# Issuing nine input transfers one at a time, in a kernel of two fused convolution blocks

## The chip, the cores and the metric

The kernel runs on one core of a Trainium2 chip. The metric is the device time of one execution in microseconds, and the figure for a kernel is the median of several runs. Where a number comes from the trace, it is of one further execution that the hardware profiler recorded.

## The reference, cut to what matters

Two blocks follow each other on x of shape (16, 32, 32, 32), fp32. The first mixes 16 expert filters for each image (the weights of the mix come from the image's channel means), convolves, scales channels and then pixels by gates, and adds x. The second is two 3x3 convolutions with weights rounded to 255 levels, each followed by a batch norm and a clipped rounding, and a rounded residual.

```python
p = jnp.mean(x, axis=(2, 3))
h = jax.nn.relu(_bn(p @ rw1.T, rbn1_g, rbn1_b))
g = jax.nn.sigmoid(_bn(h @ rw2.T, rbn2_g, rbn2_b))
rweights = jax.nn.softmax(g @ rw3.T + rb3, axis=1)
w = jnp.einsum('be,eoihw->boihw', rweights, experts)
out = lax.conv_general_dilated(x.reshape(1, B * I, H, W), w.reshape(B * O, I, K, K), ..., feature_group_count=B)
...                                  # channel gate cw
out = out * cw[:, :, None, None]
sp = jnp.concatenate([mean over channels of out, max over channels of out], axis=1)
sw = jax.nn.sigmoid(_bn(7x7 convolution of sp with sa_w, ...))
x = out * sw + x                     # end of block 1: here x is read a second time

out = _pact(_bn(_conv3x3(x, _wquant(w1)), g1, b1, m1, v1), a1)
out = _pact(_bn(_conv3x3(out, _wquant(w2)), g2, b2, m2, v2), a2)
y = _requant(out, s3) + _requant(x, s3)
return _pact(y, a3)
```

## The kernel before, in words

The 16 images are worked on in two units (`u` = 0 and 1) of eight. Each engine has its own program, written out by hand in the order in which it runs; semaphores join them. There is no scheduler: what stands first in an engine's function is issued first.

**x is loaded twice.** `xa` holds it as four groups of four images, 128 partitions of 1024 elements; the first convolution and the means read it. `xb` is the second layout, the one in which the result of the first convolution stands (a quarter of the partitions for each half image and image pair): eight transfers, four for each unit, each to 32 partitions. It is read only where block 1 ends, by the additions `y = conv + xb` (GpSimd L316 for images 0 and 1 of a unit, VectorE `add_x` for the other two), which wait until `xb_in[u]` stands at 64, that is until all four transfers of the unit have landed.

**SyncE (SP) issues the loads** at lines 239 to 257 in this order: `xa` groups 0 and 1, the experts `ex`, `xa` groups 2 and 3, the four transfers of the second block's weights (`w_raw`, `w_cols`; semaphore `w_in`), `band` (the 7x7 filter as band matrices; semaphore `band_in`), then the eight of `xb`. Nothing waits between them. Behind them on the same queue stand the waits for results and the stores of the upper image halves; GpSimd stores the lower halves. ScalarE issues the small parameters.

**TensorE (PE)** runs, in order: products on an empty tile that fill its idle time (`keep_warm`, L874); the routing of unit 0 in small products (L698 to L718); the mixing of the experts (`route_mix`, L730); then the first convolution of unit 0 (`first_product`, L749), nine filter taps of 16 products, with the routing steps of unit 1 between the taps: `route_hidden(1)` after tap 1, `route_gate(1)` after tap 3, `route_logits(1)` (L711) after tap 4, `route_spread(1)` (L718) after tap 6, `route_mix(1)` after tap 7. The convolution of unit 1, the gates, the second block's convolutions (L761, then L773) follow. An fp32 product stands in the trace as two weight loads and two matmuls, so a tap is 32 rows of each.

**VectorE** does the routing's arithmetic of unit 1 (L500 to L521), then `weight_scales` (L537 on; it waits for `w_in` at 64), the mixed filters' left taps, then the weights' integers, `band_mean` (waits for `band_in`), and later the gates.

Of the kernel before, what the change touches and what calls it, by code (L numbers as in the profile page):

```python
# [60 lines left out]
def build(nc, x, experts, w_rows, w_turned, params, band_rows, out):  # L61
# [6 lines left out]
    with ExitStack() as ctx:  # L68
# [6 lines left out]
        def sem(name):  # L75
            return ctx.enter_context(nc.semaphore(name))
# [82 lines left out]
        xb_in = [sem(f"xb_in{u}") for u in range(UNITS)]  # L159
        ex_in, par_in, ident_in, band_in, w_in = sem("ex_in"), sem("par_in"), sem("ident_in"), sem("band_in"), sem("w_in")  # L160
# [29 lines left out]
        def quad(i):  # L190
            return slice(C * i, C * (i + 1))
# [47 lines left out]
        @block.sync  # L239
        def _(sp):  # L240
            def load_group(g):
                sp.dma_start(xa[:, g, :], x_a[g]).then_inc(x_in[g], 16)

            load_group(0)
            load_group(1)
            sp.dma_start(ex[:, :, :].rearrange("p k f -> p (k f)"), experts).then_inc(ex_in, 16)
            load_group(2)
            load_group(3)
            for i in range(2):
                for dst, src in ((w_raw, w_rows), (w_cols, w_turned)):  # L250
                    four = bass.AP(src.tensor, i * C * C * TAPS, [[0, Q], [C * TAPS, C], [1, C * TAPS]])
                    sp.dma_start(dst[:, i, :], four).then_inc(w_in, 16)
            sp.dma_start(band[:, :, :, :].rearrange("p a u c -> p (a u c)"), band_rows).then_inc(band_in, 16)
            for u in range(UNITS):
                for h in range(2):
                    for s in range(2):
                        sp.dma_start(xb[quad(2 * h + s), u, :, :], x_b[u, h, s]).then_inc(xb_in[u], 16)

            for u in range(UNITS):
                for r in range(Q):  # L260
                    sp.wait_ge(res_ok, Q * u + r + 1)
                    for s in range(2):
                        sp.dma_start(out_b[u, r, 0, s], conv[quad(s), u, r, :]).then_inc(out_done, 16)
            sp.wait_ge(out_done, 16 * UNITS * Q * 2)
            sp.wait_ge(low_done, 16 * UNITS * Q * 2)
# [754 lines left out]
```

## Time and profile before

| | |
|---|---|
| runs | 123.42, 121.65, 123.56 us; median 123.42 |
| profiled execution | 122.36 us, of which the span (first to last instruction) is 120.3 us |
| mean granted TensorE clock | 0.952 |
| busy, share of the span | PE 77%, PE weight loads 41%, DVE 47%, ACT 30%, POOL 22% |
| chain that ended last, by engine | PE 73%, issue 12%, POOL 5%, ACT 4%, DVE 4% |
| instructions on PE | 2021 matmuls, 2021 weight loads |
| moved by DMA | 8.33 MB in 4129 packets |

The chain that ended last is followed back from the last instruction; its largest lines are the first convolution (L749, 18%), the filling products on `conv_ps` (L874, 11%) and the second block's products (L761, 8% on one tile). "Issue" is time in which the engine waited for nothing that the profile shows. In the 40 slices of the span (3.0 us each) the DMA engines are busy in the first ten and in the last five, and almost idle between. The queue `q1` is the one SP's transfers run on, `q10` ScalarE's, `q0` GpSimd's; `q8` and `q14` are marked "instruction".

### The profile page before, as it was taken

What the parts mean: (1) busy time and instruction counts of PE and PEld (TensorE: products, weight loads), DVE (VectorE), ACT (ScalarE), POOL (GpSimd) and SP (SyncE); (2) the same over time, 40 slices, a digit from 0 to 9 for tenths busy, and PEclk for the clock granted to TensorE, in tenths of its full rate; (3) what the DMA queues carried; (4) which work ended last, traced back from release to release, by engine and by line L of the source; (5) the groups of instructions that cost most, each with busy time, mean ns of one, the idle gap of its engine ahead of it and who ended that gap; (6) DMA issues with size and microseconds to landing.
All of it is one profiled execution on the core that took longest, in us unless ns stands there. A gap on an engine that the chain in (4) does not pass through costs nothing.

```text
span 120.3 us, 4451 instructions
## 1 busy us (share of the span) xinstructions
PE 92.8 (77%) x2021; PEld 48.9 (41%) x2021; DVE 56.1 (47%) x146; ACT 36.3 (30%) x85; POOL 26.4 (22%) x52
## 2 busy tenths in 40 slices
PE   6999999419997999988998999797999864451000
PEld 2343843101373454455434556232678753240000
DVE  1373380101359638483398522059720909806910
ACT  4225571101029280223904001101700404406640
POOL 4072000000020061000088000062700000600990
PEclk9999999995999999999999999999999999999655
DMA  2994999932000000000000000000000000420583
GB/s 63 396 422 161 244 187 173 197 89 61 1 8 0 8 0 5 0 0 5 0 0 5 0 5 0 0 5 0 5 0 5 5 5 0 109 76 0 166 264 94
DMA packets 4129, 8.33 MB, mean 69 GB/s; under 512 B 784, under 2 KB 1552, under 8 KB 4112
## 3 DMA queue, kind: packets, MB, share of 16 engines
q1 hardware_dynamic: 3312, 6.82, 21.5%
q0 software_dynamic: 512, 1.05, 3.0%
q8 instruction: 15, 0.25, 0.8%
q10 hardware_dynamic: 288, 0.20, 0.6%
q14 instruction: 2, 0.02, 0.0%
HBM read 5.96 MB, written 2.10 MB: 67 GB/s over the span
## 4 chain that ended last, share of the span: by engine, by line
PE 73%; issue 12%; POOL 5%; ACT 4%; DVE 4%; POOLq 0%
PE conv_ps L749 18%; PE conv_ps L874 11%; PE conv_ps L761 8%; PE gate_ps L874 6%; PE turn_ps L761 5%; POOL out L325 5%; PE turn_ps L730 4%; PE conv_ps L773 4%; PE turn_ps L833 4%; PE turn_ps L773 3%; PE misc_ps L846 3%; PE turn_ps L868 2%; PE gate_ps L761 2%; ACT levels L404 1%; DVE mixed L527 1%
## 5 line engine op out<-in xcount | busy, mean ns | idle before, releaser
L749 PE MATMUL conv_ps<-xa,mixed 32*32 32x496 f32 (+3 forms) x576 | 22.8, 615 | 4.6 <-issue 4.4
L874 PE MATMUL conv_ps<-idle 128*128 128x512 f16 x52 | 15.3, 440 | 1.2 <-DVE idle L471 1.2
L325 POOL DMA_DIRECT2D out<-conv x16 | 8.3, 527 | 22.7 <-ACT conv L409 22.7
L587 DVE TENSOR_REDUCE stats<-turn_ps 128x16 f32<-128x512 f32 x16 | 10.0, 684 | 5.7 <-PE turn_ps L833 5.7
L749 PEld LDWEIGHTS conv_ps<-xa,mixed 32*32 32x32 f32 x576 | 7.5, 106 | 12.0 <-issue 10.2
L316 POOL TENSOR_TENSOR y<-conv,xb 128x512 f32<-128x512 f32 x4 | 5.5, 1390 | 27.3 <-DVE conv L601 27.3
L761 PE MATMUL conv_ps<-y,w_int 32*32 32x496 f32 (+3 forms) x288 | 10.0, 580 | 0.5 <-issue 0.5
L761 PE MATMUL turn_ps<-y,w_int 32*32 32x496 f32 (+3 forms) x144 | 9.5, 579 | 0.8 <-issue 0.8
L761 PE MATMUL misc_ps<-y,w_int 32*32 32x496 f32 (+3 forms) x72 | 9.5, 580 | 0.0
L761 PE MATMUL gate_ps<-y,w_int 32*32 32x496 f32 (+3 forms) x72 | 9.5, 580 | 0.0
L773 PE MATMUL turn_ps<-qa,w_mat 32*32 32x496 f16 (+3 forms) x144 | 5.0, 373 | 5.1 <-issue 5.1
L874 PE MATMUL gate_ps<-idle 128*128 128x512 f16 x35 | 8.2, 380 | 0.0
L874 PEld LDWEIGHTS conv_ps<-idle 128*128 128x128 f16 x52 | 5.1, 111 | 7.3 <-issue 3.3
L409 ACT ACTIVATE conv<-total,out_step 128x512 f32<-128x512 uint8 x8 | 5.6, 719 | 2.8 <-DVE total L639 2.8
L617 DVE TENSOR_SCALAR levels<-turn_ps,bn_scale,bn_bias 128x512 uint8<-128x512 f32 x2 | 1.6, 810 | 10.0 <-PE turn_ps L761 5.5
L761 PEld LDWEIGHTS conv_ps<-y,w_int 32*32 32x32 f32 x288 | 4.6, 103 | 4.0 <-issue 2.1
L319 POOL TENSOR_SCALAR xb<-y,out_ninv 128x512 f32<-128x512 f32 x8 | 5.4, 696 | 3.0 <-DVE y L606 3.0
L773 PE MATMUL conv_ps<-qa,w_mat 32*32 32x496 f16 (+3 forms) x288 | 4.8, 372 | 1.6 <-issue 1.6
L761 PEld LDWEIGHTS turn_ps<-y,w_int 32*32 32x32 f32 x144 | 4.9, 103 | 2.8 <-issue 2.0
L773 PEld LDWEIGHTS turn_ps<-qa,w_mat 32*32 32x32 f16 x144 | 3.3, 88 | 6.3 <-issue 6.2
L291 POOL TENSOR_TENSOR bn_scale<-bn_scale,w_scale 128x2 f32<-128x2 f32 x1 | 0.2, 196 | 24.2 <-DVE inv_diag L541 24.2
L639 DVE TENSOR_TENSOR total<-ratio,xb 128x512 uint8<-128x512 f32 x8 | 5.3, 687 | 0.0
(132 smaller groups left out, 148.8 us busy)
## 6 DMA issues: line engine op xcount, KB each, us to landing
xa<-in_x SPq DMA_DIRECT2D x4, 512.0 KB, 6.3
xb<-in_x SPq DMA_DIRECT2D x8, 256.0 KB, 10.8
out<-conv SPq DMA_DIRECT2D x16, 64.0 KB, 2.0
out<-conv POOLq DMA_DIRECT2D x16, 64.0 KB, 2.1
ex<-in_experts SPq DMA_DIRECT2D x1, 576.0 KB, 6.4
band<-in_band_rows SPq DMA_DIRECT2D x1, 384.0 KB, 15.6
w_raw<-in_w_rows SPq DMA_DIRECT2D x2, 144.0 KB
w_cols<-in_w_turned SPq DMA_DIRECT2D x2, 144.0 KB
```

The costliest lines, as they stand in the source:

```text
L316: nc.gpsimd.tensor_tensor(y_inner(u, r), conv[:, u, r, :], xb[:, u, r, :], ALU.add).then_inc(y_pool, 1)
L319: nc.gpsimd.tensor_scalar(xb[:, u, r, :], y_inner(u, r), out_ninv[:, 0:1], MAGIC, ALU.mult, ALU.add)\
L325: pool.dma_start(out_b[u, r, 1, s], conv[quad(2 + s), u, r, :]).then_inc(low_done, 16)
L409: nc.scalar.activation(conv[:, u, r, :], total[:, u, r, :], ACT.Copy, scale=out_step[:, 0:1]).then_inc(res_ok, 1)
L587: ins = nc.vector.tensor_reduce(dst, pixels, AX.X, op)
L639: nc.vector.tensor_tensor(total[:, u, r, :], ratio[:, u, r, :], xb[:, u, r, :], ALU.subtract).then_inc(total_ok, 1)
L730: mm = nc.tensor.matmul(turn_ps[0:3 * C, 256 * a + 64 * k:256 * a + 64 * (k + 1)], ex[:, k, 3 * C * a:3 * C * (a + 1)], route_mat[:, u, :, ...
L749: return nc.tensor.matmul(dst, mixed[quad(row), u, a, b, s::2], src[:, rows + top:rows + low, left + b - 1:right + b - 1], start=start, st ...
L761: return nc.tensor.matmul(dst, w_int[quad(row), 0, C * (3 * a + b):C * (3 * a + b + 1)], src[:, a + top:a + low, left + b - 1:right + b - ...
L773: return nc.tensor.matmul(dst, w2_mat[quad(row), term, C * (3 * a + b):C * (3 * a + b + 1)], src[:, rows + top:rows + low, left + b - 1:ri ...
L833: mm = nc.tensor.transpose(turn_ps[:, at:at + P], conv[:, u, r, P * k:P * (k + 1)], ident)
L874: nc.tensor.matmul(ps, idle[:, 0:P], idle[:, :], start=True, stop=True)
```

## The change

SP waits for the four weight transfers before it issues `band`, for `band` before the first of `xb`, and for each `xb` transfer before the next. No other engine's program is touched, and the order of the transfers stays as it was.

```diff
                     sp.dma_start(dst[:, i, :], four).then_inc(w_in, 16)
+
+            sp.wait_ge(w_in, 16 * 4)
             sp.dma_start(band[:, :, :, :].rearrange("p a u c -> p (a u c)"), band_rows).then_inc(band_in, 16)
+            sp.wait_ge(band_in, 16)
             for u in range(UNITS):
                 for h in range(2):
                     for s in range(2):
                         sp.dma_start(xb[quad(2 * h + s), u, :, :], x_b[u, h, s]).then_inc(xb_in[u], 16)
+                        sp.wait_ge(xb_in[u], 16 * (2 * h + s + 1))
```

## Rows read from the trace of the kernel before

**Rows 1.** Chain of waits in order of time: start us, us, what

```profile
22.29 4.44 issue
...
95.69 1.57 issue
...
106.84 1.74 issue
```

**Rows 2.** Timeline of PE, 14 to 34 us: start, length, line, operation, count, idle before

```profile
16.72 2.35 PE L749 MATMUL conv_ps<-xa,mixed 32*32 32x512 f32 x64 [0.15 <-ACT mixed L355]
...
26.73 1.89 PE L749 MATMUL conv_ps<-xa,mixed 32*32 32x465 f32 x17 [4.44 <-issue]
...
28.70 3.06 PE L749 MATMUL conv_ps<-xa,mixed 32*32 32x496 f32 x64
...
32.00 1.12 PE L749 MATMUL conv_ps<-xa,mixed 32*32 32x465 f32 x32
```

**Rows 3.** Windows, busy us (x instructions) per engine, PEclk, DMA share, GB/s

```profile
0.00:16.85 16.85, 15.52 (x91) 7.18 (x105) 7.25 (x38) 7.68 (x22) 4.34 (x18) 1.00 0.80 250
0.00:22.29 22.29, 20.96 (x222) 9.23 (x222) 8.73 (x43) 9.10 (x27) 4.34 (x18) 1.00 0.87 230
26.73:33.90 7.17, 7.17 (x127) 2.61 (x128) 2.24 (x10) 0.36 (x2) 0.00 (x0) 0.76 0.14 33
33.90:41.20 7.30, 6.57 (x134) 3.45 (x138) 5.04 (x16) 3.77 (x13) 0.62 (x3) 1.00 0.01 3
41.20:46.00 4.80, 4.80 (x137) 2.53 (x137) 2.47 (x8) 2.92 (x5) 2.20 (x3) 1.00 0.00 0
97.26:101.12 3.86, 2.22 (x128) 1.63 (x127) 1.93 (x4) 1.45 (x2) 0.00 (x0) 1.00 0.02 4
...
104.85:108.58 3.73, 1.99 (x130) 1.55 (x130) 0.00 (x0) 0.00 (x0) 0.62 (x2) 1.00 0.33 92
```

**Rows 4.** Page, DMA queues of the whole span: packets, MB, share of 16 engines

```profile
q8 instruction: 15, 0.25, 0.8%
```

**Rows 5.** DMA queues, 16.75 to 24 us: the only queue with packets

```profile
q1 hardware_dynamic: 742, 1.33, 107.5%
```

**Rows 6.** DMA queues, 24.00 to 24.25 us

```profile
q8 instruction: 1, 0.02, 33.0%
```

**Rows 7.** DMA, 97.25 to 99.75 us, 40 slices of 0.0625 us; one packet

```profile
GB/s 0 0 0 0 0 0 0 0 0 0 0 0 0 0 0 0 0 0 262 0 0 0 0 0 0 0 0 0 0 0 0 0 0 0 0 0 0 0 0 0
```

**Rows 8.** Page, TensorE clock granted in 40 slices of 3.0 us

```profile
PEclk9999999995999999999999999999999999999655
```

**Rows 9.** Timeline of DVE, 20 to 34 us

```profile
22.08 0.19 DVE L501 RECIPROCAL r_gate<-r_exp 32x8 f32<-32x8 f32 x1
...
29.58 0.28 DVE L511 TENSOR_SCALAR r_wgt<-r_num,r_inv 8x128 f32<-8x128 f32 x1
...
32.45 0.75 DVE L537 TENSOR_REDUCE w_max<-w_raw 128x2 f32<-128x576 f32 x1
```

**Rows 10.** DMA, 9 to 12 us, 40 slices of 0.075 us

```profile
GB/s 546 328 437 437 328 492 219 328 140 101 147 131 92 108 77 108 108 61 123 92 92 123 61 123 92 92 123 61 123 77 108 133 174 164 61 123 133 92 205 61
```

**Rows 11.** DMA, 12.25 to 24 us

```profile
DMA packets 1334, 2.33 MB, mean 199 GB/s; under 512 B 120, under 2 KB 418, under 8 KB 1334
```

**Rows 12.** Page, DMA issues: queue, count, KB each, median us from issue to landing

```profile
xb<-in_x SPq DMA_DIRECT2D x8, 256.0 KB, 10.8
out<-conv SPq DMA_DIRECT2D x16, 64.0 KB, 2.0
...
w_raw<-in_w_rows SPq DMA_DIRECT2D x2, 144.0 KB
```

**Rows 13.** Instructions on the tile xb, last line: transfers from issue to landing

```profile
DMA to landing us min/median/max: 6.0/10.8/16.7
```

**Rows 14.** Timeline of POOL, 55 to 82 us

```profile
59.87 2.98 POOL L316 TENSOR_TENSOR y<-conv,xb 128x512 f32<-128x512 f32 x2 [14.37 <-DVE conv L601]
...
79.19 2.50 POOL L316 TENSOR_TENSOR y<-conv,xb 128x512 f32<-128x512 f32 x2 [12.90 <-DVE conv L601]
```

## The prediction

> **What bounds the kernel now.** The chain of waits comes first, since it says which work ended last. From the first convolution to the last (L749 to L773) it runs mostly over PE, so what PE loses there is lost at the end too. The pieces to look for are those marked issue, in which PE stands although nothing in the profile holds it. There are five long ones: 4.44 us at 22.29 us, in the first convolution, and four of 1.57 to 1.74 us between 95.69 and 108.58 us [rows 1]. The windows tell what the late ones are. From the resumption at 97.26 to that at 101.12 us PE does 128 matmuls and 127 weight loads, and from 104.85 to 108.58 us 130 of each [rows 3]: a stop after each 256 instructions or so. The queue `q8`, marked instruction, brings 15 packets with 0.25 MB in the whole span [rows 4], one for about each such piece of PE's 2021 matmuls and 2021 weight loads. So I read the stops as PE waiting for its next piece of program. The third view, the DMA of 97.25 to 99.75 us, shows the packet some 1.1 us after PE enters a new piece (slice 19 of 40, 98.4 us) [rows 7], and the piece fetched by it is there when PE resumes at 101.12: **3.7 to 3.9 us from entering a piece until the next but one can run**, in which stores at a DMA share of 0.33 make no difference (3.73 us) [rows 3].
>
> The 4.44 us stop is of the same kind, but its packet was late. PE had done 222 + 222 instructions at 22.29 us; 256 fewer, 188, had been done by 16.8 us (91 + 105 in the window to 16.85) [rows 3]. By the late stretch the packet should have started near 17.9 us and its piece have been ready by 16.8 + 3.9 = 20.7, 1.6 us before PE needed it. But from 16.75 to 24 us `q1` alone has packets, 742 of them, and keeps the 16 DMA engines full (107.5%) [rows 5]; the first `q8` packet of the span starts between 24.00 and 24.25 us [rows 6], more than 7 us after the piece was entered. What fills the engines there are weights, `band` and the eight `xb`, and none of them is needed before 32 us [rows 9, 14].
>
> **The change, term by term.** Nine transfers that stood in the queue together now go singly: behind the weights at most one is under way.
>
> *The stop.* PE goes on at 22.29 instead of 26.73 us: **4.44 us** [rows 1].
>
> *The clock.* After the stop PE ran at 0.5 of the clock (1.2 instead of 2.4 GHz) for about one slice of 3 us [rows 8]. At the full level 64 matmuls of L749 took 2.35 us, 36.7 ns each; after the stop 17 took 1.89 and 64 took 3.06 us [rows 2]. At the full rate that is 0.62 and 2.35: **1.27 + 0.71 = 1.98 us**. By 32.00 us the rate is back (32 in 1.12 us).
>
> *What could be late next.* `route_logits(1)` needs `r_gate`, written at 22.27 us [rows 9], and would now run at 22.9: nothing is lost. The arithmetic of its softmax (from the end of the 17 products at 28.62 to the end of L511 at 29.86, 1.2 us) lies beside two taps of 2.35 us. The next piece is entered at 22.29 and ready by 26.2; it is needed after 256 more instructions, at 33.90 - 6.4 = 27.5. Then 27.5 + 3.9 = 31.4 against 34.8, and 34.8 + 3.9 = 38.7 against 39.6 [rows 3]. So every piece is there in time, by 0.9 to 3.4 us. `weight_scales` moves from 32.45 to 26.0 us [rows 9] and needs the weights. All that follows on PE hangs on PE, ACT and DVE, and shifts whole. The four late stops stay: they come from PE's own pace.
>
> *The weights.* They are issued as before. Their stretch begins near 9.7 us, where the rate falls to about 92 GB/s [rows 10]; four times 147 KB [rows 12] at that rate is 6.4 us, so they land at about 16.1 us, ten us before they are needed.
>
> *band and xb.* Bounds for one lone transfer of 256 KB: below, the 2.0 us of a 64 KB store [rows 12] and the other 197 KB at 199 GB/s [rows 11], 3.0 us; above, the shortest landing in the present queue, 6.0 us [rows 13]. I take 3.5, near the lower end, since nothing stands ahead of it. `band` (393 KB) takes 2.0 + 328 KB at 199 GB/s, 3.6 us, and lands at about 19.8 us; its reader stands behind `weight_scales` on DVE. `xb` of unit 0 has landed after four more transfers, at 31.8 (bounds) to 43.8 us, of unit 1 at 43.8 to 67.8 (with 3.5: 47.8). The readers move from 59.87 and 79.19 to 53.4 and 72.8 us [rows 14], so 5 us are left at worst. Behind the waits on SP stand only the stores, which need finished results of the last convolution. These waits cost nothing; their cover is the time until block 1 ends, and each us by which unit 1's last landing passes 72.8 would cost one us.
>
> **Sum:** 4.44 + 1.98 = 6.42 us. Of the profiled execution's 122.36 (span 120.3) 115.9 is left. That execution lies 1.06 below the median of the three runs, 123.42, whose own spread is 1.9; from the median it is 117.0. I forecast **116.4**, between the two.
>
> **Rival 1: the queue was not what held the packet.** Suppose that each DMA engine takes a packet from one queue and then one from the next. Then a program packet that meets a full `q1` waits for one packet of it, 0.17 us (2 KB at a sixteenth of 199 GB/s [rows 11]), comes well before 20 us whatever stands in `q1`, and the 7 us have another cause, which thinning `q1` leaves in place. The stop stays, and the time is 122.4 to 123.4. The Trainium skill (DMA: Bandwidth & Descriptors, "Queues, rings and completion order") states that rule: the engines go round the queue rows that have work, a packet at a time. The trace so far disagrees: the packet starts 7 us after its piece was entered while `q1` is full (107.5% [rows 5]), the one of rows 7 after 1.1 us with nothing beside it. I give this 0.10.
>
> **Rival 2: single transfers hold packets too.** Behind the weights one transfer is under way nearly always until 44 to 68 us. If a packet waits for a whole transfer (3.0 us) instead of running beside it, the pieces needed at 22.29, 27.5 and 39.6 us come late by 3.0 less their margins of 1.6, 1.3 and 0.9: 1.4 + 1.7 + 2.1 = 5.2 us, and the gain is all but gone (121 to 122). If it waits only for that transfer's share of one engine (256 KB / 16 at 199 / 16 GB/s, 1.3 us) just 0.4 us are lost. Between the two lies about 119. Chance 0.14, most of it still more than 2% faster.
>
> **Rival 3, slower: `xb` comes too late.** One mechanism: eight landings in a row take longer than the cover. The point of decision is 19.8 + 8t = 72.8, t = 6.6 us; slower than before by 2.5 us from 7.7 us on. At the 10.8 us that is now the median landing [rows 12], the last would land at 106.2 instead of being read at 79.19: 27 us more, about 150. For it speaks only that row, and its 10.8 us are time in a full queue. Chance 0.05, other slips included.
>
> **How the numbers follow.** Forecast 0.71 (115.2 to 117.6, from the two bases and a little left-over stop), rival 1 0.10, rival 2 0.14, rival 3 0.05. Two per cent of 123.42 is 2.5 us, about what this measurement can tell from no change: 120.95. Faster: 0.71 and 0.10 of rival 2, 0.81. Same: rival 1 and the rest of rival 2, 0.14. Slower 0.05. The range runs from the lowest run less the sum (121.65 - 6.42 = 115.2, and 0.4 for spread: 114.8) to 119.4, which takes in the middle of rival 2.
>
> **What would show it.** Right: no issue piece near 22 us in the chain, a `q8` packet near 18 us, the granted clock at 1.00 through 27 to 30 us, `route_mix(1)` at about 26.7 instead of 33.1 us, the L316 of unit 0 near 53.4. Rival 1: the packet late although `q1` is thin. Rival 2: issue pieces of 1 to 2 us near 22, 27 or 40 us. Rival 3: L316 of unit 1 waiting for a DMA instead of the gate. The prediction fails most plainly if PE stops where it did while the DMA engines are nearly idle.

## The result and the profile after

The changed kernel takes **113.94 us** (median of 4 runs, 113.72 to 114.34) against 123.49 us for the kernel before (4 runs, 121.65 to 123.65). The ratio is 0.930, with a 95% interval of 0.918 to 0.943; it is taken over the undisturbed runs of both kernels alone. The forecast was 116.4 us with a range of 114.8 to 119.4: the direction and the mechanism of the stop came out, the median lies 0.86 us under the range.

Against [rows 8, 12], the page of the changed kernel: span, TensorE clock in 40 slices, and the transfers of `xb` from issue to landing.

```profile
span 111.7 us, 4452 instructions
...
PEclk9999999999999999999999999999999999995555
...
xb<-in_x SPq DMA_DIRECT2D x8, 256.0 KB, 3.0
```

The half-clock slice near 27 us is gone. A lone `xb` transfer lands in 3.0 us (`band` in 3.3); in the full queue the median was 10.8.

Against [rows 2], the timeline of PE in the first convolution (start, length, line, count; four lines were added above it, so L749 is L753, L730 is L734):

```profile
15.83 2.35 PE L753 MATMUL conv_ps<-xa,mixed 32*32 32x512 f32 x64
...
20.16 1.45 PE L753 MATMUL conv_ps<-xa,mixed 32*32 32x465 f32 x32
21.54 0.20 PE L715 MATMUL misc_ps<-params_sb,r_gate 33*8 33x16 f32 x2
21.68 2.30 PE L753 MATMUL conv_ps<-xa,mixed 32*32 32x496 f32 x64
...
24.22 1.12 PE L753 MATMUL conv_ps<-xa,mixed 32*32 32x465 f32 x32
25.26 2.25 PE L734 MATMUL turn_ps<-route_mat,ex 128*96 128x64 f32 x24
```

No row carries an issue wait. From the first product to the mixing of unit 1 it is 25.26 - 15.83 = 9.43 us. In the kernel before the mixing starts here:

```profile
33.05 2.25 PE L730 MATMUL turn_ps<-route_mat,ex 128*96 128x64 f32 x24
```

With the first product at 16.72 [rows 2] that is 16.33 us. Against [rows 6], the DMA queues from 16.75 to 17 us:

```profile
q8 instruction: 1, 0.02, 24.2%
```

The program packet that came at 24.0 us is there at 16.9, and nothing else moves in that quarter of a microsecond. What SP waited for in its place (us in total, times, longest):

```profile
SPq L260 <- DMA xb<-in_x: 20.1, 7, 3.7
SPq L255 <- DMA w_cols<-in_w_turned: 9.7, 1, 9.7
```

Nobody needed SP then. Against [rows 14], GpSimd's additions start when VectorE's gates let them, as before:

```profile
52.10 2.97 POOL L320 TENSOR_TENSOR y<-conv,xb 128x512 f32<-128x512 f32 x2 [14.39 <-DVE conv L605]
...
71.42 2.49 POOL L320 TENSOR_TENSOR y<-conv,xb 128x512 f32<-128x512 f32 x2 [12.92 <-DVE conv L605]
```

The late stops of [rows 1] are still in the chain, each shorter or longer than before by some tenths:

```profile
87.92 1.16 issue
...
91.30 1.09 issue
...
94.38 1.46 issue
...
97.83 2.01 issue
```

### The profile page after: what moved, and what is told of

Same layout as the page of the kernel before. It is cut to its first block, busy times and chain, and to the rows that moved or that the text cites. A ratio compares the mean times of both kernels' runs of the same rounds, so it can differ in the third digit from the quotient of the medians.

```text
span 111.7 us, 4452 instructions
## 1 busy us (share of the span) xinstructions
PE 89.7 (80%) x2021; PEld 48.5 (43%) x2021; DVE 56.1 (50%) x146; ACT 36.2 (32%) x85; POOL 26.3 (24%) x52
## 4 chain that ended last, share of the span: by engine, by line
PE 76%; issue 8%; POOL 5%; ACT 4%; DVE 4%; POOLq 0%
PE conv_ps L753 17%; PE conv_ps L878 11%; PE conv_ps L765 9%; PE gate_ps L878 6%; PE turn_ps L765 5%; POOL out L329 5%; PE turn_ps L734 4%; PE conv_ps L777 4%; PE turn_ps L777 4%; PE turn_ps L837 4%; PE misc_ps L850 3%; PE turn_ps L872 2%; PE gate_ps L765 2%; ACT levels L408 1%; DVE mixed L531 1%
## 5 line engine op out<-in xcount | busy, mean ns | idle before, releaser
L753 PE MATMUL conv_ps<-xa,mixed 32*32 32x496 f32 (+3 forms) x576 | 20.4, 582 | 0.2
L878 PE MATMUL conv_ps<-idle 128*128 128x512 f16 x52 | 14.4, 419 | 1.2 <-DVE idle L475 1.2
L753 PEld LDWEIGHTS conv_ps<-xa,mixed 32*32 32x32 f32 x576 | 7.3, 104 | 6.1 <-issue 4.3
L878 PEld LDWEIGHTS gate_ps<-idle 128*128 128x128 f16 x35 | 3.3, 98 | 4.9 <-issue 1.7
L408 ACT ACTIVATE levels<-turn_ps,bn_bias,bn_scale 128x512 uint8<-128x512 f32 x2 | 1.6, 777 | 11.7 <-PE misc_ps L765 6.8
```

The source lines that it names most:

```text
L753: return nc.tensor.matmul(dst, mixed[quad(row), u, a, b, s::2], src[:, rows + top:rows + low, left + b - 1:right + b - 1], start=start, st ...
L878: nc.tensor.matmul(ps, idle[:, 0:P], idle[:, :], start=True, stop=True)
```

## The experiments

The theory to be tested is the forecast's: PE's program arrives in packets of the queue `q8`, these stood behind the loads of `q1`, and PE stopped for want of program (theory Q). Against it stand the rule that the engines take turns between queues (theory T) and the idea that only the mixture with the slow weight transfers did harm (theory W). The diffs are against the changed kernel where nothing else is said.

### Both kernels once more

> The kernel before, unchanged, profiled once more. The forecast's sum was 6.4 us, measured were 8.6 between the two profiled executions and 9.5 between the medians. Theory Q (PE's next piece of program stood in the DMA engines behind the loads): the stop near 22 us is there again, 4 to 6 us long, its program packet again between 23 and 26 us; 122 to 124 us. If the first execution's stop was an accident of that execution, it is absent here and the time is near 116.

> The changed kernel, unchanged, profiled once more: 113.7 to 114.4 us. What belongs to the change is the same again: no stop in the first convolution. What belongs to the single execution may differ: when the clock first rises (4.6 us in the first profile of it, 6.4 in that of before) and the four late stops (1.16, 1.09, 1.46, 2.01 us).

Before: 122.61 us (120.68 to 124.13), beside 123.27 for 7 further runs of it. Changed: 114.80 us (113.97 to 115.01), ratio 0.940 (0.930 to 0.950). Timeline of PE, the kernel before in its second profile:

```profile
16.35 2.35 PE L749 MATMUL conv_ps<-xa,mixed 32*32 32x512 f32 x64 [0.15 <-ACT mixed L355]
...
25.85 1.75 PE L749 MATMUL conv_ps<-xa,mixed 32*32 32x465 f32 x17 [3.93 <-issue]
...
32.11 2.25 PE L730 MATMUL turn_ps<-route_mat,ex 128*96 128x64 f32 x24
```

The changed kernel in its second profile:

```profile
16.22 2.35 PE L753 MATMUL conv_ps<-xa,mixed 32*32 32x512 f32 x64 [0.15 <-ACT mixed L359]
...
25.65 2.25 PE L734 MATMUL turn_ps<-route_mat,ex 128*96 128x64 f32 x24
```

In the kernel before the stop is there again (3.93 us, packet at 23.1). From the first product to the mixing it is 15.76 us here and 16.33 in the first profile; in the changed kernel 9.43 both times. So the change is worth **6.3 to 6.9 us in this stretch**. The four late stops add up to 6.68 and 5.97 us before and to 5.72 and 6.39 us after: they differ between executions, not between kernels. So does the time at which the first convolution starts: 16.72 and 16.35 us before, 15.83 and 16.22 after.

### xb in one burst

```diff
-                        sp.wait_ge(xb_in[u], 16 * (2 * h + s + 1))
```

> Weights and band are still waited for, but the eight transfers of xb go together, from about 20 us. Theory Q: the first program packet (16.9 us) is as early as in the changed kernel; the eight transfers, some 1.2 us each at the rate of a lone one, fill the engines until about 30, and the second packet, 22.3 in the changed kernel, waits until then; PE stops at about 25.5 us for some 6 us and runs at half clock after it: 120 to 122.5 us. Theory T (the engines take turns between queues, a program packet waits for one packet): no stop, 114. Theory W (only the mix with the slow weight transfers did harm): no stop, 114.

115.50 us (114.22 to 119.12), ratio 0.937 (0.922 to 0.951). No stop in the profile: the expected time and place were missed. PE entered its second piece at 20.5 us, when the first of the eight were just under way, and the packet came at 22.2. The third was late as theory Q has it: PE entered the piece at 26.1 us, `q1` filled the engines, and the packet shows in the DMA queues from 30.25 to 30.5 us:

```profile
q8 instruction: 1, 0.02, 31.1%
```

That is 4.2 us, but what it brought was needed only at 33.4. So a late packet need not cost anything; whether it does is a matter of when PE enters a piece and how long it works on it. Two of the four runs took 116.7 and 119.1 us; they have no trace, so whether a late packet cost them that time is not shown. The other two took 114.2 and 114.3, as long as the changed kernel.

### The wait for the weights alone

```diff
-            sp.wait_ge(band_in, 16)
-                        sp.wait_ge(xb_in[u], 16 * (2 * h + s + 1))
```

> Only the wait for the weights is kept; band and the eight of xb go together from 16.5 us. Theory Q: the first program packet gets through at about 17, just ahead of band; the second waits for the end of the queue, near 28 us; PE stops at about 25.5 us for 4 to 5 us, with half clock after it: 119 to 121 us. Theories T and W: no stop, 114.

120.13 us (115.35 to 121.77). The first packet came at 19.8 us, not near 17 as expected, and cost 0.2 us. The second came at 27.6, 5.1 us after its piece was entered, and PE stopped, as its timeline shows:

```profile
30.19 2.50 PE L732 MATMUL turn_ps<-route_mat,ex 128*96 128x64 f32 x14 [1.97 <-issue]
```

The clock in the 40 slices of the page, 3.0 us each:

```profile
PEclk9999999999558999995999999999999999996555
```

The median is as expected (one of the four runs took only 115.35), but in the profiled execution, of 121.77 us, the parts are not: the stop is 2.0 us instead of 4 to 5, and the clock's loss is larger. It is at half (1.2 GHz) in two slices and part of a third after the stop and once more near 55 us. This profile and the one before refute T and W: `q1` held no weights by then, and a packet came 4 to 5 us after its piece was entered.

### Four, two, one at a time

```diff
-                        sp.wait_ge(xb_in[u], 16 * (2 * h + s + 1))
+                sp.wait_ge(xb_in[u], 16 * 4)
```

in the one kernel, and in the other

```diff
-                        sp.wait_ge(xb_in[u], 16 * (2 * h + s + 1))
+                    sp.wait_ge(xb_in[u], 16 * 2 * (h + 1))
```

> Weights and band waited for, xb in two goes of four transfers, each go when the last has landed. Theory Q: a packet waits for what is ahead of it, at most four transfers of about 1.2 us; the second one, 22.3 us in the changed kernel, comes at about 25, its piece is ready at 27.6 instead of being needed at 26.1: a stop of 1 to 2 us, 115 to 117 us, between the changed kernel and the burst of eight. Theories T and W: 114.

> The same with two transfers at a time. Theory Q: at most 2.4 us stand ahead of a packet, about what the second piece has to spare (1.7 us by the forecast): 113.7 to 115 us. The dose of theory Q over transfers at a time, 1, 2, 4, 8, is then 113.9, about 114.3, 116, 121. Theories T and W: 114 throughout.

Four: 115.42 us (114.18 to 115.75), the second packet at 25.2 us, and a stop:

```profile
27.86 1.40 PE L734 MATMUL turn_ps<-route_mat,ex 128*96 128x64 f32 x14 [0.55 <-issue]
```

Two: 114.61 us (113.97 to 114.79). Its profile has no stop as long as that, but one tap is stretched, 1.76 us instead of 1.45:

```profile
20.81 1.76 PE L753 MATMUL conv_ps<-xa,mixed 32*32 32x465 f32 x32
```

PE entered its first piece at 16.6 us, while the lone `band` was under way, the packet came at 19.1, and PE stood 0.3 us for the piece that it brought. Up to there SP's program is that of the changed kernel, so this comes from a single transfer, not from the pairs. One at a time: 113.94 and 114.80. The times alone do not show the expected order: one and two differ by less than the two groups of one, and four and eight have nearly the same median. That four do harm is seen in the 0.55 us of that profile.

### Without the first two waits

```diff
-            sp.wait_ge(w_in, 16 * 4)
-            sp.wait_ge(band_in, 16)
```

> The waits for weights and for band are taken out, those between the eight of xb are kept; band and the first xb then stand behind the weights in the queue. Theory Q: the first program packet meets one band and one xb transfer beside the end of the weights, at most some 2 us of work, and the spare time is about 1.6: 113.7 to 115 us; the two first waits of the change are worth nothing or nearly so. Theory W (mixing with the weights is what harms): the stop in the first convolution comes back at least in part, 116 to 122.

114.60 us (113.35 to 115.26), ratio 0.940 (0.926 to 0.956), packets at 17.4 and 22.0 us, no stop. Beside the waits between the eight of `xb`, those for weights and `band` bring nothing, and theory W's 116 to 122 did not come. The reverse holds less firmly: with the first two waits alone (`xb` in one burst) two runs of four were as fast and the profile had no stop. Either set kept these two packets early; only with the single transfers were all four runs this fast.

### Extra loads, ahead of xb and ahead of the weights

```diff
+            for g in range(G):
+                sp.dma_start(extra[:, g, :], x_a[g]).then_inc(extra_in[g], 16)
```

Four loads of 512 KB, put into the kernel before between `band` and `xb`:

> The kernel before, with four more loads of 512 KB (x once more, into a tile nobody reads) put between band and xb in SP's queue: the backlog ahead of the program packet is made larger. Theory Q: the packet waits for them too, at the 400 GB/s of such loads some 5 us longer, so it comes at about 29 us, PE stops for some 9 to 10 us in place of 4, and the time is 126 to 129 us. Theory T (turns between queues, the stop has another cause): the stop stays as it was, 122 to 124 us.

123.55 us (121.61 to 125.17), ratio 0.990 (0.984 to 0.996): theory Q's 126 to 129 was wrong. The time is the one that theory T expected, but the stop did not stay as it was. PE's timeline has two in place of one, and the first is shorter:

```profile
22.63 1.07 PE L755 MATMUL conv_ps<-xa,mixed 32*32 32x465 f32 x17 [1.06 <-issue]
...
32.31 2.50 PE L736 MATMUL turn_ps<-route_mat,ex 128*96 128x64 f32 x14 [3.90 <-issue]
```

The first packet came at 20.0 us although `q1` was full and stayed so to 28 us and beyond. So a packet does not wait for the queue's end. Nor did it in the kernel before, where `q1` moved another 0.44 MB from 24 to 30 us. What `q1` moved between PE's entering a piece and the packet is the same each time it was full (DMA queues; the first row is the kernel before, 16.8 to 24.0 us; then this kernel, 16.1 to 20.0 and 22.65 to 29.6 us):

```profile
q1 hardware_dynamic: 735, 1.32, 107.4%
```
```profile
q1 hardware_dynamic: 399, 1.29, 103.0%
```
```profile
q1 hardware_dynamic: 645, 1.29, 105.7%
```

1.29 to 1.32 MB in 399 to 735 packets: bytes, not packets. Behind the second, `q1` went on, from 29.75 to 32 us:

```profile
q1 hardware_dynamic: 232, 0.41, 87.8%
```

> The changed kernel with the same four extra loads, put ahead of the weights: 2.1 MB more are moved, but they have drained by about 15 us, before the program packet is asked for. The weights then land near 21.5 us, band near 25. Theory Q: the packets near 17 and 22 us come as early as in the changed kernel, no stop in the first convolution, 113.9 to 115 us. If it is the amount of data in the first 30 us that counts and not its place, the stop comes back in part, 116 us or more.

The same loads in the changed kernel, ahead of the weights: 114.47 us (113.91 to 115.17), ratio 0.931 (0.926 to 0.937), packets at 17.2 and 21.8 us. 2.1 MB more cost nothing where no packet is due.

### A queue on few engines

```diff
+            for j in range(4):
+                more = bass.AP(w_rows.tensor, (j % 2) * C * C * TAPS, [[0, Q], [C * TAPS, C], [1, C * TAPS]])
+                sp.dma_start(w_more[:, j, :], more).then_inc(more_in, 16)
+            sp.wait_ge(more_in, 16 * 4)
             sp.wait_ge(w_in, 16 * 4)
```

> The changed kernel with four more transfers of the weights' form (into a tile nobody reads) behind the weights; SP waits for those too. Such transfers ran at about 92 GB/s with a DMA share of a quarter, so they keep few of the 16 engines busy, until about 22.5 us, through the requests near 17 and 22 us. Theory Q by engine (a packet waits only for what stands ahead of it on its own engine, and its engine is not one of these): packets as early as in the changed kernel, no stop, 113.9 to 115 us. If any long queue on SP's side holds it: the first packet comes near 22.5 and PE stops for 3 to 4 us, 118 to 121 us.

115.26 us (115.05 to 115.38), a little above the 115 expected, without a stop in the first convolution. DMA queues from 16.35 to 22 us:

```profile
q1 hardware_dynamic: 479, 0.53, 26.4%
q8 instruction: 2, 0.03, 2.5%
```

`q1` worked without a break at a quarter of the engines' time, and the packets came 1.1 and 1.0 us after their pieces were entered. A long queue is harmless where it leaves engines free; that the packet's own engine was one of the free ones is an inference.

### Extra loads behind xb

```diff
                         sp.dma_start(xb[quad(2 * h + s), u, :, :], x_b[u, h, s]).then_inc(xb_in[u], 16)
+            for g in range(G):
+                sp.dma_start(extra[:, g, :], x_a[g]).then_inc(extra_in[g], 16)
```

This too is put into the kernel before.

> The kernel before with the four extra loads of 512 KB behind xb instead of ahead of it. In four full queues so far (both profiles of before, both packets with the extra loads ahead) q1 moved 1.29 to 1.32 MB between PE's entering a piece and the program packet. Theory D (a packet waits for a bounded depth of about 1.3 MB of the queue): the first packet comes as in before, 23 to 24 us, with a stop of 4 us; the second waits for about 1.3 MB more, which at 400 GB/s is 3.3 us, and is still in time: 121.5 to 124 us. Theory Q as first put (it waits for all that was issued ahead): the first packet comes after the extra loads, near 29 us, the stop is about 9 us, 127 us or more.

124.40 us (123.80 to 125.54), ratio 1.033 (1.018 to 1.047). PE's timeline has two stops:

```profile
26.44 1.75 PE L755 MATMUL conv_ps<-xa,mixed 32*32 32x465 f32 x17 [4.22 <-issue]
...
35.57 1.40 PE L736 MATMUL turn_ps<-route_mat,ex 128*96 128x64 f32 x14 [1.82 <-issue]
```

`q1` up to the two packets, from 16.75 to 23.65 us and from 26.45 to 33.15:

```profile
q1 hardware_dynamic: 728, 1.32, 107.0%
```
```profile
q1 hardware_dynamic: 447, 1.41, 103.6%
```

Theory D, the bounded depth, holds: the first packet came at 23.7, not 29. It missed the second stop, since I had 400 GB/s for that stretch and the profile has 210. In both kernels with extra loads each piece that PE entered while `q1` was full thus had a late packet.

### Fewer instructions late

```diff
-                terms = 2 if kind == 2 else 1
+                terms = 2 if kind == 2 and u == 0 else 1
```

> The changed kernel without the low halves of the second weights for unit 1 in the last convolution (that part of the weights is left out): 144 products fewer, 288 instructions fewer on PE. Theory P (the late stops are PE waiting for program, 256 instructions per 3.73 us): the late stretch shortens by 288 / 256 x 3.73 = 4.2 us and one of the four late stops is gone: 110 to 111 us, unless VectorE's work on unit 0 holds the end. If the stretch is bound by the products themselves (128 in about 2.1 us): 2.3 us less, 112 to 112.5.

110.19 us (109.26 to 110.53). Three late stops are left in the chain:

```profile
88.62 1.44 issue
...
92.28 1.36 issue
...
95.62 1.48 issue
```

PE's last product ended at 97.49 us, 8.87 us after the first of them began, against 12.69 and 13.19 us in the two profiles of the changed kernel: 3.8 to 4.3 less. That is the price of 288 instructions in pieces of program (4.2), not of 144 products (2.3). In that stretch PE waits for its program, with no queue in the way.

## Why the prediction was right, and where it was off

*The mechanism* came out. The packet foreseen near 17.9 us came at 16.9, in an execution that was 0.9 us ahead. The next pieces were there in time, no stop took the old one's place, the clock stayed at its full level to 100 us, the mixing of unit 1 began at 25.3 instead of 33.1.

*The sum* was 6.42 us; the stretch gave 6.90 and 6.33 in two pairs of profiles. In the first pair the missing 0.48 is mostly in the stop's term. The timeline of PE before, ahead of the stop:

```profile
21.05 1.24 PE L749 MATMUL conv_ps<-xa,mixed 32*32 32x465 f32 x15
```

I priced the other 17 products of that tap at 0.62 us beside these 1.24; run on, all 32 took 1.45. The 15 had carried the time in which the last of them emptied. That is 0.41 us; the other 0.07 is in the clock's second part.

*The base* was the step that failed: 115.9 to 117.0 us was to be left, 113.94 was. The sum was taken off one execution, and off the median of three runs, as if the rest of an execution were always the same. Of 8.64 us between the first two profiled executions 6.90 are the stretch, 0.89 is an earlier start (the 22 filling products took 6.58 instead of 7.47 us) and nearly all the rest the late stops; in the second pair, 120.68 to 114.59, the start gave 0.13 and the late stops took back 0.42. The change does not touch either: that they stood on its side in the first pair was luck. Between the medians lie 9.6 and 7.8 us. Over all groups runs of before go from 120.3 to 125.0 us, those of the changed kernel from 113.7 to 115.0. What a stop costs is uneven: the clock was at half for about one slice of 3 us in both profiles of before, for more than three with the weights' wait alone. Runs of before that took 124 us or more have a mean granted clock of 0.908 to 0.925, those under 121.5 us 0.937 to 0.952. So the long ones lost more clock; where in the span, and whether to this stop, no trace shows. The low end of the range came from the lowest of three runs, 121.65 us; later runs of the same kernel go down to 120.26, and 6.42 less than that is 113.84.

*The small terms.* The weights landed at 16.5 us (16.1 foreseen), `band` at 19.8 (19.8), the last `xb` at 45.3 (47.8, with 3.2 us from one to the next where 3.5 was taken), long before 71.4.

*Rival 1*, as it was worked out, with one packet of 2 KB ahead of the program's, is refuted: in the kernel before and in four others a packet came 4 to 7 us after its piece was entered, with `q1` filling the engines. What the forecast called a packet wants care here. The Trainium skill (DMA: Bandwidth & Descriptors, "Queues, rings and completion order") states that the engines take a packet from each queue row in turn, and that such a packet is a run of about 9 to 17 descriptors, 64 at most. The trace disagrees with turns after a single packet of the profile: 399 to 735 of them went first, 25 to 46 for each of the 16 engines if they are spread evenly. If a packet of the profile is one descriptor, turns between runs of up to 64 are not excluded by these counts.

*Rival 2* is refuted in its dear form: beside single transfers the second packet came 1.8 us after its piece was entered in the first profile, 0.9 in the second, and no piece was late. In a small form it is real: a lone `band` held the first packet until 2.5 us after its piece was entered in the profile with two at a time, and PE lost 0.3 us. In the first profile of the changed kernel that packet came just before `band` began to move, which was luck. With four at a time it is 0.55 us. *Rival 3* did not come up.

## What to carry to other kernels

An issue wait on PE, with DMA engines full beside it, is worth a look at the instruction queue: loads that nobody needs soon can hold back the program itself, and the cost here was the stop and its clock. It is enough to keep the queue short at the moments when PE enters a new piece; two transfers at a time did as well as one here, and extra data ahead of the weights was free. When pricing the end of a stop, compare starts across it, since the last products before it carry their own emptying.

## What the runs showed of the hardware

PE consumed its program in pieces of 256 instructions. Counted with its semaphore instructions, the stops in these profiles stand behind the 450th and the 706th and, late, the 3522nd, 3778th and 4034th. In the late stretch of both kernels PE had the next but one piece 3.3 to 4.0 us after entering a piece; at 2.0 to 2.2 us of work per piece this is what bounds the end of the kernel.

A program packet that met a full and long `q1` waited for 1.29 to 1.41 MB of it in six cases, whether that was 399 packets or 735, and neither for the whole queue nor for one packet of the profile. When PE entered the piece, SP had issued 1.8 MB more than `q1` had moved in the two profiles of before; with the extra loads it was 3.3 MB more at the first piece and 2.0 at the second. Where less was issued and not yet moved, the packet waited for most of it: 0.88 of 0.90 MB (eight at a time, third piece), 1.11 of 1.23 (the wait for the weights alone, second piece) and 0.73 of 0.73 (four at a time, second piece), but only 0.31 of 0.52 where the burst had just begun (eight at a time, second piece). What sets the depth of 1.3 MB was not settled.
